# Experts' slots: GpSimd's store three steps behind; modulation rows on groups of 32 output partitions

## The diff under test

GpSimd's store of step s - 2 becomes a store of step s - 3, written behind the mask of step s. The modulation rows are made in two sets, rows 0 and 1, and rows 2 to 5, each row on a group of 32 output partitions of one bank. For that, the weights (the activated c) are widened with zeros from 2 to 32 columns, and the matmuls of a set alternate between its rows; a set waits until the weights of all its rows have landed. One copy takes a whole set out of the bank, one turn serves two rows, and the gates are computed on 64 partitions of 512 elements in place of 2 of 1024. Behind the slots, VectorE's order becomes: set 0, its columns, set 1, additions 0 and 1, gates, columns, the other additions.

```diff
-    SLOTS = 4
-    TURNED = (0, 1, 4, 5)
+    SETS = ((0, 1), (2, 3, 4, 5))
+    EACH = 32
 
     def __init__(self, nc, ctx, g, name, c_cols, wmod_chunks, banks, pieces, row=None):
         sb = lambda n, s: ctx.enter_context(nc.sbuf_tensor(f"{name}_{n}", s, F32))
...
         self.g, self.c_cols, self.wmod_chunks = g, c_cols, wmod_chunks
         self.row_banks, self.col_banks = banks[0:2], banks[2:4]
         self.c = sb("c", [P, KT, B])
-        self.silu_c = sb("silu_c", [P, KT, B])
+        self.silu_c = sb("silu_c", [P, KT, self.EACH])
         self.pieces = pieces
-        self.row = sb("row", [B, self.SLOTS, D]) if row is None else row
-        self.c_in, self.silu, self.row_mm, self.row_out, self.cols, self.chain = (
-            sem(n) for n in ("c_in", "silu", "row_mm", "row_out", "cols", "chain"))
+        row = sb("row", [P, 3, D]) if row is None else row
+        self.row, self.sign = row[:, 0:2, :], row[0:2 * self.EACH, 2, :]
+        self.cleared, self.c_in, self.silu, self.row_mm, self.row_out, self.cols, self.chain = (
+            sem(n) for n in ("cleared", "c_in", "silu", "row_mm", "row_out", "cols", "chain"))
         self.w_in = [sem(f"w_in{n}") for n in range(6)]
 
     def load_c(self, queue):
...
     def load(self, queue, n, k):
         queue.dma_start(self.pieces[n][:, k, :], self.wmod_chunks[n * KT + k]).then_inc(self.w_in[n], 16)
 
+    def dve_clear(self, dve):
+        dve.memset(self.silu_c[:, :, :], 0.0).then_inc(self.cleared, 1)
+
     def act(self, act):
         act.wait_ge(self.c_in, 16)
-        act.activation(self.silu_c[:, :, :], self.c[:, :, :], ACT.Silu).then_inc(self.silu, 1)
-
-    def pe_rows(self, pe, ns):
-        for n in ns:
-            if n == 0:
-                pe.wait_ge(self.silu, 1)
+        act.wait_ge(self.cleared, 1)
+        act.activation(self.silu_c[:, :, 0:B], self.c[:, :, :], ACT.Silu).then_inc(self.silu, 1)
+
+    def pe_rows(self, pe, which):
+        pe.wait_ge(self.silu, 1)
+        for n in self.SETS[which]:
             pe.wait_ge(self.w_in[n], 16 * KT)
-            if n >= 2:
-                pe.wait_ge(self.row_out, n - 1)
-            for k in range(KT):
-                mm = pe.matmul(self.row_banks[n % 2][0:B, :], self.silu_c[:, k, :], self.pieces[n][:, k, :],
-                               start=(k == 0), stop=(k == KT - 1))
-            mm.then_inc(self.row_mm, 1)
-
-    def pe_columns(self, pe, ns):
-        for n in ns:
-            at = self.TURNED.index(n)
-            pe.wait_ge(self.row_out, n + 1)
-            for j in range(KT):
-                col = (at % 2 * KT + j) * B
-                mm = pe.transpose(self.col_banks[at // 2][:, col:col + B],
-                                  self.row[0:B, n % self.SLOTS, j * P:(j + 1) * P], self.g.ident[0:B, 0:B])
-            mm.then_inc(self.cols, 1)
-
-    def dve_rows(self, dve, ns):
-        for n in ns:
-            dve.wait_ge(self.row_mm, n + 1)
-            if n == self.SLOTS:
-                dve.wait_ge(self.cols, 2)
-            dve.tensor_copy(self.row[0:B, n % self.SLOTS, :], self.row_banks[n % 2][0:B, :]).then_inc(self.row_out, 1)
-
-    def dve_columns(self, dve, pair):
-
-        if pair == 0:
+        for k in range(KT):
+            for at, n in enumerate(self.SETS[which]):
+                mm = pe.matmul(self.row_banks[which][at * self.EACH:(at + 1) * self.EACH, :], self.silu_c[:, k, :],
+                               self.pieces[n][:, k, :], start=(k == 0), stop=(k == KT - 1))
+        mm.then_inc(self.row_mm, 1)
+
+    def turned(self, which):
+
+        return slice(which * 2 * self.EACH, (which + 1) * 2 * self.EACH)
+
+    def pe_columns(self, pe, which):
+        own, wide = self.turned(which), 2 * self.EACH
+        pe.wait_ge(self.row_out, which + 1)
+        for j in range(KT):
+            mm = pe.transpose(self.col_banks[which][:, j * wide:(j + 1) * wide],
+                              self.row[own, which, j * P:(j + 1) * P], self.g.ident[own, own])
+        mm.then_inc(self.cols, 1)
+
+    def dve_rows(self, dve, which):
+        own = slice(0, len(self.SETS[which]) * self.EACH)
+        dve.wait_ge(self.row_mm, which + 1)
+        dve.tensor_copy(self.row[own, which, :], self.row_banks[which][own, :]).then_inc(self.row_out, 1)
+
+    def dve_columns(self, dve, which):
+        if which == 0:
             self.link = Chain(dve, self.chain)
-        link = self.link
-        dve.wait_ge(self.cols, 2 * pair + 2)
-        mod, m = self.g.mod, 3 * pair
-        cols = self.col_banks[pair][:, 0:2 * KT * B].rearrange("p (m n) -> p m n", m=2)
-        link(dve.tensor_copy(mod[:, m:m + 2, :], cols))
-        link(dve.tensor_scalar(mod[:, m + 1, :], mod[:, m + 1, :], 1.0, None, ALU.add))
+        link, m = self.link, 3 * which
+        dve.wait_ge(self.cols, which + 1)
+        cols = self.col_banks[which][:, 0:KT * 2 * self.EACH].rearrange("p (j a n) -> p a j n", j=KT, a=2)
+        to = [self.g.mod[:, m + a, :].rearrange("p (j n) -> p j n", n=B) for a in range(2)]
+        link(dve.tensor_copy(to[0], cols[:, 0, :, 0:B]))
+        link(dve.tensor_scalar(to[1], cols[:, 1, :, 0:B], 1.0, None, ALU.add))
 
     def dve_gates(self, dve, gate):
-
-        link, raw = self.link, self.row[0:B, 2:4, :]
-        dve.wait_ge(self.row_out, 4)
-        link(dve.tensor_scalar(gate[0:B, :, :], raw, 0.0, 2.0, ALU.is_ge, ALU.mult))
+        link, raw = self.link, self.row[0:2 * self.EACH, 1, :]
+        dve.wait_ge(self.row_out, 2)
+        link(dve.tensor_scalar(self.sign, raw, 0.0, 2.0, ALU.is_ge, ALU.mult))
         link(dve.scalar_tensor_tensor(out=raw, in0=raw, scalar=-1.0, in1=raw, op0=ALU.mult, op1=ALU.max))
         link(dve.tensor_scalar(raw, raw, 0.25, None, ALU.max))
-        link(dve.scalar_tensor_tensor(out=gate[0:B, :, :], in0=gate[0:B, :, :], scalar=-1.0, in1=raw,
-                                      op0=ALU.add, op1=ALU.mult))
+        for n in range(2):
+            own = slice(n * self.EACH, n * self.EACH + B)
+            link(dve.scalar_tensor_tensor(out=gate[0:B, n, :], in0=self.sign[own, :], scalar=-1.0,
+                                          in1=self.row[own, 1, :], op0=ALU.add, op1=ALU.mult))
 
 
 class GateRows:
...
             [g.hf[:, 2 * a:2 * a + 2, :].rearrange("p c n -> p (c n)").rearrange("p (k n) -> p k n", k=KT)
              for a in range(2)] + \
             [own_w[:, :, :, :].rearrange("p m c n -> p (m c) n")[:, 0:KT, :], eights[:, NT:NT + KT, :]]
-        mod = Modulation(nc, ctx, g, "m1", next_c, next_wmod, g.bank[0:4], pieces, row=eights[0:B, NT + KT:NT + 2 * KT, :])
+        mod = Modulation(nc, ctx, g, "m1", next_c, next_wmod, g.bank[0:4], pieces, row=eights[:, NT + KT:NT + KT + 3, :])
         block = ctx.enter_context(nc.Block())
 
         @block.sync
...
                     pool.wait_ge(s_["h_mm"], s - 1)
                 pool.tensor_copy(owners[:, s % 2, :], slots.is_owner[:, s:s + 1].to_broadcast([E0, GROUP]))\
                     .then_inc(s_["owners_set"], 1)
-                if s >= 2:
-                    store(s - 2)
-            store(STEPS0 - 2)
-            store(STEPS0 - 1)
+                if s >= YS:
+                    store(s - YS)
+            for s in range(STEPS0 - YS, STEPS0):
+                store(s)
             for r in range(YS):
                 pool.wait_ge(y_out[r], 16 * len(range(r, STEPS0, YS)))
             pool.wait_ge(s_["h_mm"], STEPS0)
...
                     turn_x(s + 2)
                 down_group(s, now)
                 now = later
-            mod.pe_rows(pe, range(4))
-            mod.pe_columns(pe, (0, 1))
-            mod.pe_rows(pe, (4, 5))
-            mod.pe_columns(pe, (4, 5))
+            mod.pe_rows(pe, 0)
+            mod.pe_columns(pe, 0)
+            mod.pe_rows(pe, 1)
+            mod.pe_columns(pe, 1)
 
         @block.scalar
         def _(act):
...
                 dve.scalar_tensor_tensor(out=prod[:, m, b, :], in0=g.bank[n % 2 * 2 + 1][:, :], scalar=bias[:, m, 1:2],
                                          in1=silu[:, n % 2, :], op0=ALU.add, op1=ALU.mult).then_inc(s_["prod_done"], 1)
 
+            mod.dve_clear(dve)
             router.dve(dve)
             dve.wait_ge(s_["small_in"], 48)
             product(0)
...
                                              scalar=slots.gate[:, j, t:t + 1], in1=g.y[:, t, :],
                                              op0=ALU.mult, op1=ALU.add).then_inc(s_["added"], 1)
 
-            for n in range(6):
-                mod.dve_rows(dve, (n,))
-                if n == 3:
-                    mod.dve_columns(dve, 0)
-                if n >= 2:
-                    add(n - 2)
+            mod.dve_rows(dve, 0)
+            mod.dve_columns(dve, 0)
+            mod.dve_rows(dve, 1)
+            for t in range(2):
+                add(t)
+            mod.dve_gates(dve, g.gate1)
             mod.dve_columns(dve, 1)
-            mod.dve_gates(dve, g.gate1)
-            for t in range(4, NT):
+            for t in range(2, NT):
```

(16 more changed lines are left out.)

## The computation

```python
mod = (_silu(L0_c) @ L0_wmod).reshape(L0_c.shape[0], 6, 1, -1)      # c: 2 x 512, wmod: 512 x 3072
sa, ca, ga, sb, cb, gb = (mod[:, 0], mod[:, 1], mod[:, 2], mod[:, 3], mod[:, 4], mod[:, 5])
ga = (2 * (ga >= 0) - 1) * jnp.maximum(jnp.abs(ga), 0.25)
gb = (2 * (gb >= 0) - 1) * jnp.maximum(jnp.abs(gb), 0.25)
h = _layernorm(x, axis=-1) * (1 + ca) + sa
x = x + ga * _L0_attn_ref(h, ...)
h = _layernorm(x, axis=-1) * (1 + cb) + sb
x = x + gb * _L0_ffn_ref(h, ...)
...
def step(y, p):                                                      # layer 0, one expert of 16
    w1, b1, w2, b2, w3, b3, ge = p
    h = jax.nn.silu(xt @ w1 + b1) * (xt @ w2 + b2)
    return (y + ge[:, None] * (h @ w3 + b3), None)
```

## Where the time went without the edit

| what | value |
|---|---|
| time, median of 3 (lowest, highest) | 1664.45 us (1663.61, 1664.72) |
| time of the profiled execution, its span | 1661.59 us, 1659.5 us |
| mean granted TensorE clock | 0.949 |
| busy: TensorE (PE), VectorE (DVE), ScalarE (ACT), GpSimd (POOL) | 1396.4, 884.0, 793.7, 497.7 us |
| TensorE waits for the owners' mask (page, line 1129) | 33.1 us in all, before 29 steps |
| start of the kernel: last splits of VectorE, last modulation work, first load of the next stage | to 32.98, to 42.52, at 44.03 us |
| slots: first matmul of step 2, of step 31 | 982.52, 1145.69 us |
| behind the slots: first gather issued, last gather issued, last addition ends, next stage's first load | 1156.29, 1176.83, 1185.44, 1186.91 us |

### Profiler output for the unedited kernel

The page is one execution under the profiler, slowest core; times in us unless marked ns, Lnnn a source line. Parts: engine busy times, 40 slices in busy tenths (PEclk is TensorE's granted clock), DMA queues, the critical chain, the costliest instruction groups (busy, mean ns, idle before and its releaser), DMA issues. The chain is left out here.

```text
span 1659.5 us, 22497 instructions
## 1 busy us (share of the span) xinstructions
PE 1396.4 (84%) x7532; PEld 1019.4 (61%) x7532; DVE 884.0 (53%) x2383; ACT 793.7 (48%) x1794; POOL 497.7 (30%) x488
## 2 busy tenths in 40 slices
PE   6689999999999989999875997878369677777678
PEld 2578788877887878877755444543158333333567
DVE  6466666766666666666645501011753555553344
ACT  3366766766666675766641222121041455554131
POOL 0552433534244242433200311112445111112340
PEclk9899999999999999999995999899679999998879
DMA  5220100101011010150006634333500000000201
GB/s 203 83 55 16 45 14 7 52 13 47 12 37 34 7 51 1 45 196 21 1 1 224 255 120 142 124 108 106 161 1 1 1 2 1 2 1 26 70 7 45
DMA packets 51955, 97.03 MB, mean 58 GB/s; under 512 B 7261, under 2 KB 15725, under 8 KB 51843
## 3 DMA queue, kind: packets, MB, share of 16 engines
q1 hardware_dynamic: 46003, 78.76, 14.5%
q0 software_dynamic: 5120, 16.78, 2.8%
q10 hardware_dynamic: 720, 0.06, 0.0%
HBM read 72.51 MB, written 23.08 MB: 58 GB/s over the span
## 5 line engine op out<-in xcount | busy, mean ns | idle before, releaser
L549 POOL TENSOR_TENSOR a_turned<-a_by_cos,a_by_sin 128x512 f32<-128x512 f32 x80 | 103.0, 1288 | 406.1 <-DVE a_by_sin L731 406.1
L689 ACT ACTIVATE a_probs<-a_probs,a_negmax 128x128 f32<-128x128 f32 (+3 forms) x256 | 143.1, 559 | 125.0 <-DVE a_negmax L748 123.8
L1643 DVE CUSTOM_DVE_ANT_0 banks<-banks,shade 128x128 f32<-128x128 f32 (+3 forms) x256 | 117.1, 525 | 85.8 <-PE banks L1523 85.8
L748 DVE CUSTOM_DVE_ANT_0 a_probs<-banks,shade 128x128 f32<-128x128 f32 (+3 forms) x256 | 124.4, 486 | 69.8 <-PE banks L101 66.4
L697 ACT ACTIVATE a_probs<-a_probs,a_rsum 128x128 f32<-128x128 f32 (+3 forms) x256 | 140.8, 550 | 0.0
L764 DVE TENSOR_TENSOR a_pt_lo<-banks,a_pt_hi 128x512 fp32r<-128x512 f32 x160 | 105.3, 681 | 33.7 <-ACT a_pt_hi L704 32.9
L1591 ACT ACTIVATE a_probs<-banks 128x512 f32<-128x512 f32 (+1 forms) x192 | 85.5, 533 | 73.7 <-PE banks L1534 73.7
L731 DVE TENSOR_TENSOR a_by_sin<-a_plain,a_table 64x512 f32<-64x512 f32 x160 | 119.2, 745 | 2.2
L99 PE MATMUL banks<-a_wo_hi,a_o_hi 128*128 128x512 f32 x256 | 106.4, 416 | 15.0 <-issue 15.0
L555 POOL TENSOR_TENSOR a_qk_lo<-a_turned,a_qk_hi 128x512 fp32r<-128x512 f32 x80 | 105.4, 1320 | 25.1 <-ACT a_qk_hi L674 25.1
L758 DVE RECIPROCAL a_rsum<-a_rowsum 128x1 f32<-128x1 f32 x256 | 42.0, 164 | 121.3 <-ACT a_probs L689 118.1
(11 more groups left out here) (315 smaller groups left out, 3407.0 us busy)
## 6 DMA issues: line engine op xcount, KB each, us to landing
a_raw<-in_chunks SPq DMA_DIRECT2D x72, 256.0 KB, 2.6
rows_in<-a_nought SPq DMA_DIRECT2D x64, 128.0 KB, 1.9
w<-in_w SPq DMA_DIRECT2D x16, 512.0 KB, 8.1
xs<-rows_in SPq DMA_DIRECT2D x32, 256.0 KB, 2.6
rows_out<-e_prod POOLq DMA_DIRECT2D x32, 256.0 KB, 2.7
wmod_first<-in_wmod SPq DMA_DIRECT2D x24, 256.0 KB, 7.1
w<-in_w SPq DMA_DIRECT2D x16, 256.0 KB, 9.0
k<-in_l_chunks SPq DMA_DIRECT2D x16, 256.0 KB, 4.7
```

The source lines that it names most:

```text
L549: pool.tensor_tensor(turned[:, n % 2, :], by_cos[:, :], by_sin[:, :], ALU.add).then_inc(s_["roped"], 1)
L689: act.activation(p_, p_, ACT.Exp, scale=-1.0, bias=negmax[:, n % ring:n % ring + 1], accum_out=rowsum[:, n % ring:n % ring + 1]).then_inc( ...
L748: dve.tensor_tensor_reduce(out=probs[:, unit % 2, h, 0:w], in0=score_banks[n % 3][:, 0:w], in1=g.shade[:, TT * P - w:], scale=-1.0, scalar ...
L1643: dve.tensor_tensor_reduce(out=unmasked, in0=unmasked, in1=g.shade[:, TT * P - w:], scale=-1.0, scalar=-NEG, op0=ALU.add, op1=ALU.min, acc ...
```

## On the chip

The edit saved 3.1% of the run time.

| what | before | after |
|---|---|---|
| time, median (lowest, highest), 4 runs each | 1664.59 us (1663.61, 1669.0) | 1613.84 us (1612.08, 1617.91) |
| ratio, 95% interval | | 0.9694 (0.9667 to 0.972) |
| profiled execution, its span | 1661.59, 1659.5 us | 1612.5, 1610.8 us |
| mean granted TensorE clock | 0.949 | 0.947 |

What follows compares the result with a forecast made beforehand. It took TensorE's own 4.25 us to bound each slot step, and the sixteen gathers the end after the slots. Savings of 35 + 4 + 4 = 43 us gave 1621.5 us, between 1613 and 1631.

Steps and rivals of the forecast that it cites:

- Slots: Slots' steps: without TensorE's wait for GpSimd's owners, 29 steps fall from 5.50 to 4.25 us, saving 35 us.
- Start: Modulation at the start: 32 passes side by side take about 4 us, not 13.89; next stage starts 4 us earlier.
- Behind the slots: Modulation after the slots: fewer VectorE copies, smaller gates; sixteen gathers bound the end, near 1181.5 for 1185.44, 4 us.
- The way to slower, 1670 us: Padded matmuls don't overlap, and slots' stores and loads wait longer than the 1.18 us replaced; about 1670 us; slower: 0.02.

## Looking back

### Why the time fell by 51 us, and where the forecast of 43 was short

The forecast was 1621.5 us, between 1613 and 1631; the 1613.84 us measured lie just inside.

The main cause is an order in GpSimd's program. It wrote the mask that each slot step's first matmul reads behind a store that had to wait for ScalarE's copy of a step's result; TensorE stood still for 1.13 us in each of 29 steps. With the store three steps behind in place of two, the mask comes out one step ahead, the wait is gone and TensorE's own work sets the step, 4.25 us. This change alone, on the kernel before, gave 1626.39 us against 1665.57, and steps 2 to 31 took 123.2 us in place of 163.2. With the masks taken away from the changed kernel and the store put back to two steps behind, the stretch also took 123.2 us: the mask's place behind the store was the cost, not the store.

**Slots, forecast 35 us, measured 40.** The step was right in its mechanism, and each step saved 1.20 us. The term was mis-sized, since it counted every step before at 5.45 to 5.50 us. Three of them took 7.13 or 7.14, at half the clock. The gaps bring that on, by one profile of each kernel: in the profiles with the gap open (the kernel before, and the changed kernel with the store put back to two steps behind) 3 and 5 of 29 steps ran at half clock; in the four with the gap closed none of 116 did; and with the gap filled by matmuls whose result nobody reads, at the same step length, none of 29, and steps 2 to 31 took 158.12 us in place of 166.54. That kernel's time fell from 1662.73 to 1651.68 us; the part beyond 8.4 us lies in stretches that the filling didn't touch. Each half-clock step costs 1.68 us, so 29 x 1.20 + 3 x 1.68 = 39.8 us, of 39.96 measured. The 33.1 us of waits for the mask that the profile lists before the change can't show this part: it is hidden in matmuls that take longer, 3.67 us for eight passes in place of 1.99.

The Trainium skill, TensorE: Matmul & The Clock Gate, section "A second HAM failure mode: psum-queue depth-cycling", tells of a kernel in which TensorE idles briefly between groups of matmuls often enough for its clock to go down and up again; the traces here agree, with gaps of 1.13 us.

**Start, forecast 4 us, measured 5.8.** It was rightly foreseen that 32 passes on four groups take about 4 us (3.64), and that VectorE's splits then come last. Three terms were off. From the gates' store to the next stage 2.6 us pass, where 3.6 had been allowed. The gates took 3.0 us, where 2.6 had been allowed. And the splits, taken as unmoved, end at 31.96 us in place of 32.98. Half of that goes with rows 0 and 1 leaving their bank in one copy: from VectorE's first statistics of the input to the end of the splits 18.75 us pass, where it was 19.28. The other half is luck: those statistics wait for the input's load, and began at 13.21 us in place of 13.70, where the seven profiles have 13.05 to 13.71.

**Behind the slots, forecast 4 us, measured 3.0.** GpSimd's sixteen gathers took over from VectorE as the end, as foreseen. The last pair landed for additions that ended at 1133.88 us, 35.67 behind step 31's first matmul in place of 39.75 before, which is the 4 us; but the next stage then began 2.55 us later, where it had been 1.47. The same 1.47 us stood in both profiled kernels with the old modulation and 2.55 to 2.67 in all five with the new one, so this 1.1 us came with the change; its cause stays open.

**The overlap is what the modulation gains by.** With all passes of one row issued ahead of those of the next, which leaves about half of the overlap (32 passes in 8.86 us, against 3.64 and 13.89), and VectorE's smaller work kept, the time was 1624.31 us in place of 1613.84, and behind the slots it was slower than the kernel before (42.51 against 41.22 us from step 31's start). How the 1.9 us that the start kept divides between the remaining overlap, the smaller gates and an input 0.2 us earlier wasn't separated.

**The way to slower, 1670 us, didn't come.** It had the padded matmuls not overlap, and transfers in shorter steps become a longer wait than the mask's. The matmuls overlapped, and at 156 GB/s in place of 118 no transfer became a wait: TensorE was busy for 122.24 of 123.21 us.

The total moved by more than these stretches explain in some runs: attention, router and the rest, untouched by the edits, took between 1403.1 and 1411.5 us in the seven profiles. Most of that goes with TensorE's clock. The two longest, 1411.5 and 1409.9 us, had it at half clock for 165 and 160 us; the kernels before and after, at 1404.3 us both, for 147 and 146. It isn't all of it, as the kernel with the filled gaps took 1405.4 us with 141 at half clock. So a sum of stages is sharper here than a difference of medians: it gives the modulation 8.8 us, the medians 11.6 (50.75 of the whole change less the 39.18 of the store's lag alone, each beside its own kernel before).

### What to carry to other kernels

Where an engine serves another engine's next step and also does work that waits for the last one, put the service first, or let the waiting work lag until its wait is over when its turn comes; price it by comparing a step with the wait against one without, if the trace has both. Where TensorE has a short gap in each step, look for steps that are longer at a lower granted clock, and count them on top of the gap. Several products with two columns of weights each can share the array on groups of 32 output partitions; interleave them pass by pass, as issued row after row they kept only part of the overlap here.

### What the runs showed of the hardware that was not expected

- With gaps of 1.13 us, one in each step of 5.45, TensorE's clock fell to 0.50 in some steps (3 of 29 before the change); the fall showed up inside a stretch of eight back-to-back passes, after a gap and not in it: a gap ended at 1042.55 us and the clock fell at about 1043.2. With matmuls in the gap whose result nobody reads (1.28 us by the profile) it stayed at 1.00.
- Matmuls on different groups of output partitions don't keep the program's order: with all passes of one row issued ahead of those of the next, row 4's first pass started at 1120.06 us and the last three of row 3, ahead of it in the program, at 1120.48, 1120.91 and 1121.34. The Trainium skill, TensorE: Matmul & The Clock Gate, Part 3, section "The mechanism", has matmuls start and end strictly in program order. For their starts these rows show otherwise, and the measurement decides.
- A stationary operand read with a zero stride (one column of owners spread to 128) cost TensorE nothing here: its weight loads took 182 ns as with the mask, and the step stayed at 4.25 us.
